# Attention in pairs of steps, with row-tiled score matmuls and alternating ScalarE and VectorE work

### What is the reference?

```python
q, k, v = heads(norm(x) @ Wq + bq), heads(ctx @ Wk + bk), heads(ctx @ Wv + bv)   # layer 3: no biases
scores = einsum('bhqd,bhkd->bhqk', q, k) * scale        # layer 2: masked keys become -1e15
x = x + merge(einsum('bhqk,bhkd->bhqd', softmax(scores), v)) @ Wo + bo
x = x + ffn(norm(x))                                    # routed experts in layers 0, 2 and 3
```

### What does the change do?

Q and K keep one copy of every head, in its own rows, and the DMA copies and the zeroed rows go. Two steps are one pair: their scores are matmuls of 64 rows (layer 2: 32 rows) that alternate between the rows of two heads and between the two pairs of score banks. In layers 0 and 3 a head's scores are now three products (high by high, low by high, high by low) in 6 matmuls where 4 stood, in layer 2 they stay 4. A phase is a loop over pairs: TensorE computes both scores of the next pair at once, then two parts of the product with V, then the two steps' transposes, with slots for fills before, between and behind them. VectorE and ScalarE each do the next pair's first head, an evacuation, the second head, an evacuation. The probabilities have four buffers in place of two. R is a transpose in place of a matmul by the identity.

```diff
+        self.probs = 4 if packed else 2
...
-PAIR = [(0, ("O0",)), (1, ("Q", 0)), (1, ("R1",)), (2, ("K", 0, 0)), (3, ("K", 0, 1)), (4, ("O1",)),
-        (5, ("V", 0)), (6, ("V", 1)), (6, ("R0",))]
-QUAD = [(0, ("Q", 0)), (1, ("O0",)), (3, ("R1",)), (4, ("K", 0, 0)), (6, ("K", 0, 1)), (8, ("V", 0)), (9, ("O1",)), (11, ("R0",)), (13, ("V", 1))]
+PAIR = [((0, 0), ("O0",)), ((0, 1), ("Q", 0)), ((0, 2), ("R1",)), ((1, 0), ("K", 0, 0)), ((1, 1), ("K", 0, 1)),
+        ((2, 0), ("O1",)), ((2, 1), ("V", 0)), ((2, 2), ("R0",)), ((3, 1), ("V", 1))]
+QUAD = [((0, 1), ("O0",)), ((0, 2), ("R1",)), ((1, 1), ("Q", 0)), ((2, 1), ("K", 0, 0)), ((3, 1), ("K", 0, 1)),
+        ((4, 1), ("O1",)), ((4, 2), ("R0",)), ((5, 1), ("V", 0)), ((7, 1), ("V", 1))]
...
-                    Q = sb(nm + "_Q", [P, B, nh, TB], F32R, own)
-                    K = sb(nm + "_K", [P, B, 1 if att.twice else nh, 2, SK], F32R, own)
+                    Q = sb(nm + "_Q", [P, B, 1 if att.twice else 2, TB], F32R, own)
+                    K = sb(nm + "_K", [P, B, 2, SK], F32R, own)
...
-                prob = sb(nm + "_prob", [P, 2, SK], F32, own)
+                prob = sb(nm + "_prob", [P, att.probs, SK], F32, own)
...
-                    def copy_rows(b, n_split):
-
-                        sp.wait_ge(qk_split, n_split(1))
-                        for h in range(nh):
-                            sp.dma_start(Q[other_rows[h], b, h, :].bitcast(F32), q_low[own_rows[h], :].bitcast(F32)).then_inc(qk_copied, 16)
-                        for n in range(SK // N):
-                            sp.wait_ge(qk_split, n_split(n + 2))
-                            for h in range(nh):
-                                part = K[:, b, h, :, n * N:(n + 1) * N].bitcast(F32)
-                                sp.dma_start(part[other_rows[h]], part[own_rows[h]]).then_inc(qk_copied, 16)
...
-                                last = nc.tensor.matmul(FB[:, q * P:(q + 1) * P],
-                                                        rexp[:, q].rearrange("p h r -> p (h r)"), ident[:],
-                                                        start=True, stop=True)
+                                last = nc.tensor.transpose(FB[:, q * P:(q + 1) * P],
+                                                           rexp[:, q].rearrange("p h r -> p (h r)"), ident[:])
...
-                            for part in range(2 if att.packed else 0):
-                                last = nc.tensor.matmul(S[s % 2][n][:, :], Q[:, b, h, t * P:(t + 1) * P],
-                                                        K[:, b, 0 if att.twice else h, part, n * N:(n + 1) * N],
-                                                        start=(part == 0), stop=(part == 1))
-                            for c in range(0 if att.packed else ncc):
-                                lhs = Q[:, b, c if ncc > 1 else h, t * P:(t + 1) * P]
-                                last = nc.tensor.matmul(S[s % 2][n][:, :], lhs, K[:, b, c, n * N:(n + 1) * N],
+                            for c in range(ncc):
+                                last = nc.tensor.matmul(S[s % 2][n][:, :], Q[:, b, c, s * P:(s + 1) * P],
+                                                        K[:, b, c, n * N:(n + 1) * N],
                                                         start=(c == 0), stop=(c == ncc - 1))
                         last.then_inc(scores_ready, 1)
+
+                    def pair_scores(s, b):
+
+                        t = s // nh
+                        products = [(0, 0), (0, 1)] if att.twice else [(0, 0), (1, 0), (0, 1)]
+                        for n in range(SK // N):
+                            for m, (i, j) in enumerate(products):
+                                for two in range(2):
+                                    r = own_rows[(s + two) % nh]
+                                    last = nc.tensor.matmul(S[two][n][:, :], Q[r, b, i, t * P:(t + 1) * P],
+                                                            K[r, b, j, n * N:(n + 1) * N],
+                                                            start=(m == 0), stop=(m == len(products) - 1))
+                                    if n == SK // N - 1 and m == len(products) - 1:
+                                        last.then_inc(scores_ready, 1)
...
+                    def paired_phase(ph, b):
+                        kind = ph[0]
+                        fl = att.fills(kind)
+
+                        def fills_at(i, slot):
+                            for k, (when, f) in enumerate(fl):
+                                if when == (i, slot):
+                                    fill(ph, f, k, 1 - b)
+
+                        for i in range(pairs):
+                            if i + 1 < pairs or kind != "last":
+                                pe.wait_ge(scores_free, count(ph, steps, 2 * i + 2))
+                            if i + 1 < pairs:
+                                pair_scores(2 * i + 2, b)
+                            elif kind != "last":
+                                pe.wait_ge(qk_split, count(ph, 3, 6))
+                                pair_scores(0, 1 - b)
+                            if i < pairs // 2:
+                                if kind != "first":
+                                    if i == 0:
+                                        pv_waits(before(ph), 1)
+                                    pv(ph, 1, 1 - b, i, pairs // 2)
+                            else:
+                                if i == pairs // 2:
+                                    pv_waits(ph, 0)
+                                pv(ph, 0, b, i - pairs // 2, pairs // 2)
+                            fills_at(i, 0)
+                            transposes(ph, 2 * i)
+                            fills_at(i, 1)
+                            transposes(ph, 2 * i + 1)
+                            fills_at(i, 2)
...
-                            for h, r in enumerate([slice(0, P)] if att.twice else own_rows):
-                                last = nc.scalar.copy(K[r, b, h, 0, cut], k_raw[r, cut])
-                            last.then_inc(k_high, 1)
+                            nc.scalar.copy(K[:, b, 0, cut], k_raw[:, cut]).then_inc(k_high, 1)
...
-                        if not (ph[0] == "first" and off < 2):
-                            act.wait_ge(tr_ready, count(ph, 2 * steps, 2 * off - 2))
-                        src = masked[:, s % 2, :] if att.mask else None
-                        if att.mask:
-                            nc.scalar.activation(prob[:, s % 2, :], src, ACT.Exp, bias=negmax[:, s:s + 1],
-                                                 accum_out=sums[:, s:s + 1]).then_inc(prob_ready, 1)
-                        else:
-                            nc.scalar.activation(prob[:, s % 2, :], SPAN[s % 2], ACT.Exp, bias=negmax[:, s:s + 1],
-                                                 accum_out=sums[:, s:s + 1]).then_inc(prob_ready, 1)
+                        if not (ph[0] == "first" and off < att.probs):
+                            act.wait_ge(tr_ready, count(ph, 2 * steps, 2 * (off + 1 - att.probs)))
+                        src = masked[:, s % att.probs, :] if att.mask else SPAN[s % 2]
+                        nc.scalar.activation(prob[:, s % att.probs, :], src, ACT.Exp, bias=negmax[:, s:s + 1],
+                                             accum_out=sums[:, s:s + 1]).then_inc(prob_ready, 1)
...
+                    def paired_phase(ph, b):
+                        kind = ph[0]
+                        fl = att.fills(kind)
+
+                        def takes_at(i, slot):
+                            for k, (when, f) in enumerate(fl):
+                                if when == (i, slot) and f[0] in ("K", "R0", "R1"):
+                                    if f[0][0] == "R" and kind != "first":
+                                        act.wait_ge(o_taken, count(ph, 2, 0 if f[0] == "R0" else -1))
+                                    take(f, fills_before(att, ph, k + 1), 1 - b)
+
+                        for i in range(pairs):
+                            more = i + 1 < pairs or kind != "last"
+                            if more:
+                                exps(ph, (2 * i + 2) % steps, 2 * i + 2)
+                            takes_at(i, 0)
+                            evacuate(ph, 2 * i)
+                            if more:
+                                exps(ph, (2 * i + 3) % steps, 2 * i + 3)
+                            takes_at(i, 1)
+                            evacuate(ph, 2 * i + 1)
+                            takes_at(i, 2)
+
+                    def evacuate(ph, s):
+                        hf, h, q = s // half, s % nh, s // nh % 2
+                        act.wait_ge(tr_ready, count(ph, 2 * steps, 2 * s + 1))
+                        if s % half == 0 and ph[0] != "first":
+                            act.wait_ge(pv_ready, count(ph, 2, hf - 1))
+                        nc.scalar.copy(probT[:, hf, h, 0:4, q * P:(q + 1) * P],
```

(116 more changed lines are left out.)

11 lines of the change are left out of this document (1 added, 10 removed).

### What did one profiled run look like?

The page is one execution under the profiler, slowest core; times in us unless marked ns, Lnnn a source line. Parts: engine busy times, 40 slices in busy tenths (PEclk is TensorE's granted clock), DMA queues, the critical chain, the costliest instruction groups (busy, mean ns, idle before and its releaser), DMA issues. The chain is left out here.

```text
span 2639.0 us, 41083 instructions
## 1 busy us (share of the span) xinstructions
PE 2217.5 (84%) x14210; PEld 1697.2 (64%) x14211; DVE 1319.0 (50%) x2410; ACT 1027.8 (39%) x1808; POOL 469.8 (18%) x476
## 2 busy tenths in 40 slices
PE   4999999992983875899999744899999997688974
PEld 3777777762872554566666533677777775578964
DVE  5565655553223455576777532555565565431111
ACT  3555555541321122555555402455555553110100
POOL 2222222212002000221111011322222221300002
PEclk8999999995997987999999856899999998799987
DMA  5111121213124000000000022111111111312131
GB/s 183 47 49 47 47 49 49 49 29 122 67 70 147 0 3 27 8 1 10 2 7 2 1 80 86 47 49 48 48 48 48 44 45 48 133 41 84 70 133 62
DMA packets 82464, 140.34 MB, mean 53 GB/s; under 512 B 12458, under 2 KB 51378, under 8 KB 78898
## 3 DMA queue, kind: packets, MB, share of 16 engines
q1 hardware_dynamic: 78552, 128.92, 16.3%
q0 software_dynamic: 3840, 10.49, 1.2%
HBM read 77.90 MB, written 19.53 MB: 37 GB/s over the span
## 5 line engine op out<-in xcount | busy, mean ns | idle before, releaser
L945 DVE COPY L_probT<-psum 128x512 f32<-128x512 f32 x392 | 271.0, 691 | 379.1 <-PE psum L629 378.1
L587 PE MATMUL psum<-L_K,L_Q 128*128 128x512 f32 x1536 | 449.1, 414 | 3.6 <-DMA L_K<-L_K 2.1
L744 ACT ACTIVATE L_prob<-psum,L_negmax 128x1024 f32<-128x1024 f32 x256 | 285.4, 1115 | 424.7 <-DVE L_negmax L831 424.6
L629 PE MATMUL psum<-ident,L_prob 128*128 128x128 f32 x3136 | 423.0, 278 | 18.8 <-ACT L_probT L766 12.9
L629 PEld LDWEIGHTS psum<-ident,L_prob 128*128 128x128 f32 x3136 | 340.1, 141 | 151.1 <-issue 110.7
L605 PE MATMUL psum<-L_probT,L_V 128*64 128x256 f32 (+2 forms) x3200 | 387.1, 392 | 4.3 <-ACT L_probT L766 4.3
L831 DVE TENSOR_REDUCE L_negmax<-psum 128x1 f32<-128x1024 f32 x256 | 313.3, 1224 | 52.7 <-PE psum L587 43.9
L587 PEld LDWEIGHTS psum<-L_K,L_Q 128*128 128x128 f32 x1536 | 260.7, 190 | 37.6 <-issue 2.2
L605 PEld LDWEIGHTS psum<-L_probT,L_V 128*64 128x64 f32 (+2 forms) x3200 | 170.4, 130 | 164.2 <-issue 95.9
L766 ACT COPY L_probT<-psum 128x512 f32<-128x512 f32 x392 | 227.5, 580 | 47.9 <-PE psum L629 42.2
L991 POOL TENSOR_TENSOR L_K<-L_k_raw,L_K 64x512 fp32r<-64x512 f32 (+1 forms) x144 | 183.3, 1273 | 264.3 <-ACT L_K L722 259.2
(11 more groups left out here) (319 smaller groups left out, 2799.5 us busy)
## 6 DMA issues: line engine op xcount, KB each, us to landing
L_K<-L_K SPq DMA_DIRECT2D x128, 256.0 KB, 3.5
L3f_up_sb<-in_L3f_up SPq DMA_DIRECT2D x8, 1888.0 KB
L_Q<-L_q_low SPq DMA_DIRECT2D x64, 128.0 KB, 2.3
L0f_up_sb<-in_L0f_up SPq DMA_DIRECT2D x8, 1024.0 KB
L3f_down_sb<-in_L3f_down SPq DMA_DIRECT2D x8, 944.0 KB
L_wqkv<-in_L_wqkv SPq DMA_DIRECT2D x20, 256.0 KB, 3.2
L_mraw<-in_L_mask SPq DMA_DIRECT2D x2, 2048.0 KB, 10.3
by_slot<-zeros SPq DMA_DIRECT2D x1, 3072.0 KB, 17.7
```

What stands on the lines that cost most here:

```text
L587: last = nc.tensor.matmul(S[s % 2][n][:, :], Q[:, b, h, t * P:(t + 1) * P], K[:, b, 0 if att.twice else h, part, n * N:(n + 1) * N], start ...
L629: last = nc.tensor.transpose(TR[i][:, j * P:(j + 1) * P], prob[:, s % 2, kt * P:(kt + 1) * P], ident[:])
L744: nc.scalar.activation(prob[:, s % 2, :], SPAN[s % 2], ACT.Exp, bias=negmax[:, s:s + 1], accum_out=sums[:, s:s + 1]).then_inc(prob_ready, 1)
L945: nc.vector.tensor_copy(probT[:, hf, h, 4:8, q * P:(q + 1) * P], TR[1][:, :].rearrange("p (k q) -> p k q", q=P)).then_inc(evac_dve, 1)
```

### What were the times without the change?

| | before |
|---|---|
| time, median of 3 runs | 2636.47 us (2631.79 to 2642.85) |
| span of the profiled execution, which is its own time | 2639.0 us |
| TensorE matmul busy | 2217.5 us, 84% of the span |
| VectorE busy | 1319.0 us, 50% |
| ScalarE busy | 1027.8 us, 39% |
| GpSimd busy | 469.8 us, 18% |
| attention of layer 0, 60 to 590 us | TensorE busy 525.59 us of 530, granted clock 1.00 |
| attention of layer 2, 1020 to 1480 us | TensorE busy 424.72 us of 460, granted clock 0.96 |
| attention of layer 3, 1840 to 2330 us | TensorE busy 447.49 us of 490, granted clock 0.94 |

### What did the forecast say?

The prediction took TensorE to bound the attentions before, and a new score-bank chain after in layers 0 and 3. About 70 us more there, 31 us back in layer 2 and 18 us at starts gave +21 us: 2655 us, within 2605 to 2730.

### Did it help?

Change in run time: +0.89%.

The changed kernel takes 2662.82 us (median of four runs, 2651.43 to 2664.54) against 2637.09 us before: a ratio of 1.0089, 95% interval 1.0063 to 1.0116, or 25.7 us more: small, but clear of the noise. The forecast was 2655 us, in a range of 2605 to 2730.

The account below looks back on a forecast made before the run.

Parts of the forecast that it names:

- a loop over the score banks: Layers 0 and 3: both score banks must be free before a pair's scores start, a new chain of 8.05 us a pair.
- The loop's length: Layers 0 and 3: 8.05 us a pair without fills; fills ahead of first transposes bring a phase to 35.6 us.
- the hand-overs behind the maximum and the exp: Layers 0 and 3: 0.35 us of the 8.05 us chain of a pair, by estimate.
- The phase before: Layers 0 and 3, kernel before: 48 steps in 200 us, so 33.3 us for a phase of 8 steps.
- the loss: Layers 0 and 3: 2.3 us more a phase than before, about 70 us more over 32 phases.
- give back 31 us: Layer 2: a phase falls from 52.5 us to about 48.6 us, so 8 phases give back 31 us.
- The loop from scores to scores: Layer 2: banks free after the maximum, no fill in the chain, 5.9 us a pair.
- The starts: Starts of the three attentions: lost copies, half-height splits and a memset save about 18 us by estimate.
- Row tiles side by side: Score matmuls: 64-row matmuls of two heads overlap, 6 slots of about 0.23 us a pair; otherwise time passes 2800 us.

### Why the forecast of a slower kernel came true, and which steps of it missed

**The main cause: a loop over the score banks, with an evacuation ahead of the second maximum.** A pair's scores need all four banks, these are free only when the second head's exp is done, and that exp waits for the second maximum, which VectorE takes only after it has copied out the first head's transposed probabilities. So scores, product with V, transposes, evacuation, maximum and exp of one pair run one behind the other: 7.78 us in layer 0, 8.7 to 9.25 us where a projection stands ahead of the transposes. On average a pair took 8.67 us (34.68 us a phase of four), where two steps took 8.52 us before (34.09 us) with TensorE not idle in the middle of layer 0. The change took 90 us of work off TensorE and gave it 24 us of idle time in 440 us of layer 0 alone, where it had none. With VectorE taking the two maxima one behind the other, ahead of both evacuations, and all else left, the kernel took 2573.6 us in place of 2662.8, and TensorE was busy for 438.6 of 440 us. The forecast named this loop as what would make the kernel slower, and that held.

**The loop's length.** Forecast 8.05 us without fills and 35.6 us for a phase; measured 7.78 and 34.68. The two parts with V took 1.88 us and not 2.0, the evacuation 0.61 and not 0.69, and the hand-overs behind the maximum and the exp 0.24 and not 0.35.

**The phase before was mis-sized, and with it the loss.** The forecast took 33.3 us for a phase of layers 0 and 3, from 48 steps in a window of 200 us, which does not hold six whole phases of uneven steps. The loads of Wo, one for two phases, give 34.09 us. The loss is 0.6 us a phase in the middle of layer 0 and 0.5 in layer 3, not 2.3: about half of this miss is the phase before, half the new one; with the first and last phases, where fills no longer hide the loop, layers 0 and 3 lost 13.2 and 9.8 us between first and last exp, 23 us where 70 were forecast.

**Layer 2 did not give back 31 us; it lost 5.2 us.** That step failed. The loop from scores to scores was sized well where nothing else stood in it (a pair of 5.8 us against 5.9 forecast), and with TensorE's code written out the layer took 397.4 us, 14 us less than before the change. But in the changed kernel TensorE stops at both turns of the loop over groups, about 6 us each, and runs at half clock for some microseconds behind each: 19.6 us of layer 2 go with them (417.0 less 397.4), and the whole kernel took 2646.6 us without them, still slower than the 2634.2 us of the kernel before beside it (ratio 1.0038, 1.0016 to 1.006). Moving the weight loads away from the turn left the stops in place (2665.9 us), so they come with the branch back and not from a collision with those loads. The record of the branch shows it directly: 3.78 and 3.69 us at the two turns, 0.22 and 0.21 us in the kernel before. The Trainium skill, page "Runtime: NRT & Kernel Launch", section "Instruction fetch mechanics", says that TensorE's instruction memory is filled in order in blocks of 16 KiB, and that a taken branch to code no longer held stalls until it is fetched. The trace agrees that the branch stalls: one stop lies at it and a second follows two matmuls on, the instruction queue moved seven packets in the 80 us around it where the kernel before moved two, and with the loop written out, where it moved four, there is no stop. That the time goes into the fetch is argued and not shown. The shorter loops of layers 0 and 3 (about 950 matmul and weight-load records a turn, 1,500 in layer 2) turned back in 0.21 to 0.23 us in the changed kernel. Open is why the kernel before, with a body about as long (763 matmul records in two phases, 750 in the 101.8 us between the turns after), passed its turns without a stop. Whether it is where the code comes to lie was not tried.

The remaining 17 us or so of layer 2's forecast gain (31 less 14) are other waits, where the forecast had neither a fill nor an uncovered evacuation in this loop: with the code written out TensorE still waits 1.4 to 1.6 us for ScalarE's evacuation at four places of every two phases, ahead of the product with V at a half and ahead of second transposes that have no fill before them, and 0.8 to 1.0 us at two more, ahead of the transposes of the reciprocals, for VectorE to take an output projection out of the bank of the fills. The clock was at 0.97 on average and no longer at 1.00. Much of this hangs on the same order as in layers 0 and 3. With both maxima first, and the stops at the turns still there, layer 2 took 395.0 us, 22 us less than in the changed kernel: its waits ahead of the product with V fell from 10.6 to 2.3 us, and those ahead of the reciprocals' transposes from 9.8 us to none, while those ahead of other transposes stayed (25 and 27 us, 11 us in the kernel before). Both edits together were not run.

**The starts gave nothing.** 18 us were forecast for lost copies, split operations and a memset. From the layer norm's transposes to the first exp layer 0 took 1.4 us more, layer 2 1.8 us less and layer 3 0.1 us less. So what went was beside the path in the kernel before, or something took its place; which of them was not measured.

**Row tiles side by side.** The forecast assumed it, with six slots or 1.55 us for a pair's scores; measured 1.58 us from their start to the next work, and 2.95 us when both heads were read from the same rows, with the kernel then at 2940.6 us. That held. So twelve 64-row matmuls cost less than the eight 128-row ones before (about 2.2 us), and the kernel is slower in spite of this saving, not for want of it.

The sum came out 7.8 us off because misses on both sides nearly cancelled: 47 us too much loss in layers 0 and 3, 36 us too much gain in layer 2, 18 us too much at the starts. So its closeness is luck, and in part its sign too: with the measured 23 us of loss in layers 0 and 3, and layer 2 and the starts as forecast, the kernel would have been some 26 us faster than before (an estimate, 23 less 31 less 18).

### What carries over to other kernels?

When work is grouped in pairs that share a resource, write down the loop that frees the resource, engine by engine and in program order, and compare it with the busy engine's own work: here a cheaper TensorE only made its wait longer. In a loop that alternates engines, put the operations that free the shared banks first and the evacuations behind them; here that took 89 us off the changed kernel. Where no fill covers the evacuation, its wait stays, as in layer 2. Size a phase by an event that comes once in a phase, not by a count in a round window.

### What did the runs show of the hardware?

- Two row tiles of 64 rows ran side by side also when three matmuls of one head came ahead of three of the other: twelve took 1.65 us in both orders, against 3.02 us in one tile. The Trainium skill, page "TensorE: Matmul & The Clock Gate", section "The mechanism", says that weight loads for free rows are pulled ahead of running matmuls, and the same section has the matmuls themselves keep strict program order at start and end. The first fits. Under strict order three in one tile should hold up the next three, which is not what this run measured; for this pattern the measurement decides. The records do not say which head a matmul belongs to, so how far ahead one tile ran is not seen.
- In the changed kernel a loop of about 1,500 matmul and weight-load records a turn stopped TensorE for 6.0 and 6.7 us at its two turns back, and the branches themselves took 3.78 and 3.69 us. A loop of the same length in the kernel before branched back in 0.22 and 0.21 us. The granted clock fell during the stop and was 0.50 behind it, until about 1252 us for a stop that ended at 1245.27.
- With TensorE's code of layer 2 written out, a stop of about 1.5 us in a stretch that was else mostly busy was followed by a reduced clock in some places and not in others: 1160 to 1180 us shows 0.91 and 1280 to 1300 us 1.00, each with one such wait (1.4 and 1.6 us). The runs do not tell the two apart.
